# Graph layers 2 and 3: dense units from the first group of edges, and two of five row splits ahead of the first addition

### Which function is being tuned?

```python
edge_index = jnp.stack([src, dst])                       # 106250 edges, 6250 nodes, rows of 256 float32
x = x + _L0_gnn_ref(_layernorm(x), edge_index, edge_weight, ...)   # two aggregations: layers 0 and 1
x = x + _L0_ffn_ref(_layernorm(x)[None], ...)[0]                   # 2 of 8 experts
x = x + _L1_gnn_ref(_layernorm(x), W1, b1, W2, b2, edge_index)     # layers 2 and 3, below
x = x + _L1_ffn_ref(_layernorm(x)[None], ...)[0]                   # top-1 of 8 experts

def _L1_gnn_ref(x, W1, b1, W2, b2, edge_index):
    ...
    norm = dinv[src] * dinv[dst]
    def gcn_conv(h, W, b):
        m = (h @ W)[src] * norm[:, None]
        return jax.ops.segment_sum(m, dst, num_segments=n) + b
    x1 = gcn_conv(x, W1, b1)
    x1 = x1 / jnp.maximum(jnp.linalg.norm(x1, axis=-1, keepdims=True), 1e-12)
    x2 = gcn_conv(x1, W2, b2)
    return x2 + x
```

### What was edited?

The list `MADE`, which says how many units have been begun by a group, starts four groups earlier with a slightly lower rate: before, groups 3, 4, 5 held 2, 2, 2 units, and now two units belong to "group -1" and two or three to every group from 0 on, so that TensorE begins with unit 0 behind product 0. The last units fall to about the same group (112). The one-hots of the first two units and the splits 0 and 1 stand ahead of the loop's first addition on VectorE; splits 2, 3 and 4 stand behind the additions of groups 0, 1 and 2.

```diff
-MADE = [min(UNITS + 1, max(0, g - 3) * 9 // 4) for g in range(-4, NGK + 1)]
+MADE = [min(UNITS + 1, max(0, g + 1) * 13 // 6) for g in range(-4, NGK + 1)]
...
                 for g in range(AHEAD):
                     load_spots(g)
                     choose(g)
+                if layer >= 2:
+                    if layer == 2:
+                        for n in units_of(-1):
+                            choose_unit(n)
+                    for u in range(2):
+                        split_rows(layer, u)
...
                         for n in units_of(g):
                             if layer == 2 and n < UNITS:
                                 choose_unit(n)
-                        if g < PARTED:
-                            split_rows(layer, g)
+                        if g + 2 < PARTED:
+                            split_rows(layer, g + 2)
```

### What does the profiler show before the change?

How to read it: one execution, slowest core, us unless ns; L and a number is a source line. 1 busy time by engine, 2 the same in 40 slices (tenths; PEclk the granted TensorE clock), 3 DMA queues, 4 the chain that set the end, 5 groups by cost and what they waited for, 6 DMA issues and landing times.

```text
span 5098.1 us, 66689 instructions
## 1 busy us (share of the span) xinstructions
PE 4030.7 (79%) x20960; PEld 3183.8 (62%) x20961; DVE 2913.8 (57%) x7680; ACT 1403.8 (28%) x3894; POOL 3401.7 (67%) x5696
## 2 busy tenths in 40 slices
PE   6886666665656667777877997999996888887999
PEld 6764444444445556666765765888885777764666
DVE  7868555555547766666665456877665332244344
ACT  6714222222232222222222331343331000033221
POOL 7877777777767787777774002777776777754222
PEclk8959777777677888888787998999998999998999
DMA  3343433333333323333332002455554554445221
GB/s 92 82 112 97 143 97 97 96 97 97 97 92 86 87 85 89 90 89 89 89 89 74 23 15 69 145 152 152 149 152 142 165 159 141 140 142 171 78 84 56
DMA packets 337544, 535.39 MB, mean 105 GB/s; under 512 B 91587, under 2 KB 246452, under 8 KB 337186
## 3 DMA queue, kind: packets, MB, share of 16 engines
q0 software_dynamic: 133168, 361.15, 25.5%
q1 hardware_dynamic: 196902, 163.10, 10.4%
q10 hardware_dynamic: 7118, 6.83, 0.4%
HBM read 439.58 MB, written 94.26 MB: 105 GB/s over the span
## 4 chain that ended last, share of the span: by engine, by line
POOL 56%; PE 20%; issue 16%; DVE 4%; ACT 2%; DMA 1%; DVEq 0%; ACTq 0%; SPq 0%; POOLq 0%
POOL WORK L924 45%; POOL PAUSE L905 10%; PE PSA L1497 4%; PE PSA L1483 4%; PE PSA L1384 3%; PE PSA L1400 3%; PE PSA L1052 2%; ACT ACC L1547 1%; PE PSA L1102 1%; DVE WORK L2462 1%; POOL slots_x L997 1%; DVE ACC L1939 1%; DMA WORK<-tab,SRC 1%; PE PSA L1095 0%; DVE ACC L2113 0%
## 5 line engine op out<-in xcount | busy, mean ns | idle before, releaser
L924 POOL DMA_INDIRECT WORK<-tab,SRC x2504 | 2410.3, 963 | 1117.7 <-issue 668.0
L1102 PE MATMUL PSA<-WORK,XIN 128*128 128x256 f32 x3032 | 968.7, 476 | 503.9 <-DMA WORK<-tab,SRC 256.5
L1102 PEld LDWEIGHTS PSA<-WORK,XIN 128*128 128x128 f32 x3032 | 689.8, 238 | 699.8 <-issue 329.7
L2113 DVE TENSOR_TENSOR ACC<-ACC,PSA 64x256 f32 x1296 | 542.2, 418 | 832.9 <-PE PSA L1102 808.4
L1102 PE MATMUL PSA<-WORK,XT 128*128 128x256 f32 x1976 | 614.3, 466 | 276.6 <-ACT XT L1580 168.1
L1102 PEld LDWEIGHTS PSA<-WORK,XT 128*128 128x128 f32 x1976 | 437.7, 233 | 399.1 <-issue 197.8
L905 POOL MEMSET PAUSE<- 128x128 bf16 x2592 | 544.4, 210 | 112.3
L1250 PE MATMUL PSA<-WORK 128*128 128x256 bf16 x2730 | 354.6, 274 | 3.0 <-DVEq L2404 3.0
L1250 PEld LDWEIGHTS PSA<-WORK 128*128 128x128 bf16 x2730 | 268.5, 99 | 36.6 <-issue 3.2
L2287 DVE TENSOR_TENSOR PRD<-DIE,WORK 128x4 f32<-128x4 f32 x186 | 30.6, 165 | 433.5 <-DMA WORK<-tab,SRC 433.0
L2086 DVE TENSOR_TENSOR XIN<-PSA,DST 128x512 f32<-128x512 f32 x392 | 265.5, 679 | 4.0 <-issue 1.9
(11 more groups left out here) (512 smaller groups left out, 6913.2 us busy)
## 6 DMA issues: line engine op xcount, KB each, us to landing
WORK<-tab,SRC POOLq DMA_INDIRECT x2504, 2.8
unit_counts_d<-WORK SPq DMA_DIRECT2D x245, 128.0 KB
WAX<-unit_counts_d SPq DMA_DIRECT2D x140, 128.0 KB
ACC<-in_L_ffn_w SPq DMA_DIRECT2D x16, 1024.0 KB
WORK<-unit_counts_d SPq DMA_DIRECT2D x105, 128.0 KB, 2.2
tab<-WORK SPq DMA_DIRECT2D x98, 128.0 KB
slots_x<-FILL SPq DMA_DIRECT2D x4, 2080.0 KB, 22.2
ACC<-slots_x SPq DMA_DIRECT2D x8, 910.0 KB
```

Source lines behind the costliest of these rows:

```text
L924: po.indirect_dma_start(out=rows[:, 0:width], out_offset=None, in_=tab[:, :], in_offset=bass.IndirectOffsetOnAxis(ap=SRC[:, c:c + 1].bitca ...
L1102: last = pe.matmul(PS[h][:, 0:D], chosen[:, j * P:(j + 1) * P], rows[:, 0:D], start=(j == 0), stop=(j == Q - 1))
L2113: return ve.tensor_tensor(rows, rows, PS[h][half, 0:D], ALU.add)
```

### How long did it take before?

| what | value |
|---|---|
| median of 3 runs | 5099.25 us (5096.72 to 5102.27) |
| profiled execution | 5099.75 us, its span 5098.1 us |
| busy: PE, DVE, POOL | 79%, 57%, 67% |
| chain that ended last, by engine | POOL 56%, PE 20%, issue 16%, DVE 4% |
| of it the gathers' line L924, the pauses' L905 | 45%, 10% |
| layer 2, first gather, end of the last | 3146.93 us, 3830.72 us |
| layer 3: first gather; the landing of the last on the chain begins | 3848.73 us; 4530.18 us |
| PE busy in 3185 to 3205, 3300 to 3400, 4000 to 4100 us | 13.03 of 20, 100 of 100, 87.89 of 100 us |
| granted TensorE clock in 3165 to 3185, 3185 to 3205, 3205 to 3240 us | 0.59, 0.73, 0.95 |
| POOL busy in 3300 to 3400, 4000 to 4100 us | 78.78, 78.77 of 100 us |
| DVE, the one-hots of one unit (L2377, L2380) | 0.41 and 0.67 us |

### What was expected?

The prediction took GpSimd's gathers to bound layers 2 and 3, without slack. It summed 11 us (layer 2 wait), 1 (slow clock) and 3 (layer 3 wait) to 15 us, giving 5114 us, range 5106 to 5122 us.

### What happened to the run time?

The edit hardly moved the run time (+0.3%).

The changed kernel took 5115.37 us (median of 11 runs, 5109.68 to 5121.87), the kernel before 5099.83 us beside it (11 runs, 5092.14 to 5104.11). The ratio is 1.003, with a 95% interval of 1.002 to 1.0039: slower by about 15.5 us. The profiled execution of after took 5114.39 us, its span is 5112.7 us.

A forecast was written before the change was run, and what follows sets the result against it.

The forecast's parts named there:

- GpSimd's gathers set the pace: Layers 2 and 3: gathers follow one another with only issue gaps, about 5.9 us a group, 6.2 in layer 2's opening.
- TensorE's idle time in the opening costs nothing: Openings of layers 2 and 3: units moved into TensorE's idle time shorten nothing, a gain of zero.
- The order in TensorE's queue: Layer 2 opening: product 3 follows unit 4 and the last split, ends near 3202 us; gather 7 starts 11 us late.
- the slow clock: Layer 2 opening: TensorE's low clock may add 1 or 2 us before it keeps pace; 1 entered the sum.
- Layer 3: Layer 3 opening: product 3 at 3895 to 3897 us against gather 7 at 3892.75, so 3 us late.
- The load of the first rows: Layer 3 opening: the load before the splits was estimated to end at about 3858 us.
- the 3.4 to 6.6 that the sum had allowed: After the last split: unit 4 takes 1.5 to 2.8 us and product 3 takes 1.9 to 3.8.
- The layer 2 term: Layer 2 opening: gather 7 starts 11 us late, plus 1 us for TensorE's low clock.
- The strongest way to the other side: Openings: product 3 in time, splits stop stretching gathers (some 3 us a layer), giving 5093 us; chance of faster 0.05.

### Why was the prediction right?

The main cause: TensorE does its matmuls in the order of the program, and the new list of units puts dense unit 4 ahead of product 3, the matmuls over the rows gathered for group 3. Unit 4 needs the last of VectorE's five splits of the first rows, so product 3 came late, and with it the place in the ring of four groups that the gather of group 7 (gather 7) on GpSimd waits for. Gather 7 waited 10.28 us in layer 2 and 6.93 us in layer 3, and the layers grew by 10.02 and 7.02 us. The kernel went from 5099.83 to 5115.37 us. With the splits moved alone it took 5101.09 us, as before; with units 0 to 3 and the splits as early as in the change, and unit 4 behind product 4, it took 5099.34 us, and product 3 ran ahead of the last split; with one unit a group later it took 5108.23 us, and the wait moved to gather 8; with 6.4 us added to the last split it took 5128.45 us, 13.1 us more than the change. The other causes considered, additions held up by the early splits and a cost of the early units themselves, do not give these times.

- **GpSimd's gathers set the pace, and early units shorten nothing.** It was predicted that TensorE's idle time in the opening costs nothing. That holds: in the kernel with four units still early and no gather waiting for TensorE over 1.36 us, the time was 5099.34 us against 5099.66 us, no gain. The median distance from group to group is 5.86 to 5.88 us in both layers of all six kernels that were run.
- **The order in TensorE's queue.** It was predicted that in layer 2 product 3 ends behind unit 4 and the last split, near 3202 us on the scale of the trace of before, with gather 7 11 us late and 1 or 2 us more for the slow clock. Product 3 released the gather at 3197.49 us in an execution that came to layer 2 3.36 us earlier, so at 3200.85 us on that scale, and the wait was 10.28 us. Nothing was lost behind it: the next gathers had only issue gaps. The Trainium skill, "Perfetto Trace Analysis", section "Per-instruction lifecycle: what the profiler-reported window actually captures", says that TensorE's instruction queue has only a limited reordering, weight loads ahead of matmuls in flight, and the other engines none. By that rule a matmul can't pass a stopped one; the trace agrees, since no matmul ran in the 7.03 us before unit 4, though product 3 had its rows and its place in PSUM.
- **Layer 3 was under-sized.** 3 us were predicted, 6.93 came. Two terms were too small. The load of the first rows was put, by an estimate that no row of before shows, at 9.3 us behind the layer's first gather (3858 against 3848.73); the first split waited for it until 11.5 us behind (3866.57 against 3855.07), so 2.2 us more. And from the fifth split's end to gather 7 it took 6.2 us (3900.01 to 3906.19), near the slow end of the 3.4 to 6.6 that the sum had allowed: the granted clock was 0.50 in the first 3 us of it and 0.57 in the next three, and product 3 took 3.40 us. The layer 2 term was 1.7 us too large (12 for 10.28). The two waits of the profiled execution make 17.2 us, where 15 were forecast; that the medians differ by 15.5 us is closer to the sum than its terms are, which is luck.
- **No gain from gathers that VectorE stretches less.** The strongest way to the other side needed product 3 in time, and the splits no longer stretching the gathers beside them. Neither came. In the first six periods of layer 2 the gathers lost 2.7 us over the 5.86 us a group after the change and 2.6 us before, in layer 3 3.2 and 2.9. Where product 3 was in time (unit 4 behind product 4) they lost 2.7 and 3.9 us, so that way too nothing was gained. A stretched gather of after, beside a split:

```profile
3169.61 1.62 POOL L924 DMA_INDIRECT WORK<-tab,SRC  x1 [0.30 <-issue]
```

  An undisturbed one takes 0.95 us. The Trainium skill, "SBUF — State Buffer", section "Who interferes with whom", says that VectorE and GpSimd share a pair of ports, which a VectorE cast in a two-port mode holds as a lock. The trace agrees in that gathers are longer where splits run; which of the split's operations did it, no run here shows. In these kernels moving splits moved this cost and did not remove it.

### What carries over to other kernels?

Before work is moved into the idle time of an engine that works in order, list what each moved piece waits for: one piece with a late input stops everything behind it, also the pieces that free another engine's buffers. Here a ring of four groups gave gather 7 14 us of slack, and the wait of one unit for one split took all of it and 10 us more. Where the pacing engine has no slack, as GpSimd here, a wait in its opening is not won back later (the two layers kept all of theirs to their ends), and filling idle time elsewhere gains nothing.

### What was not expected of the hardware?

The early units raised TensorE's granted clock in the opening of layer 2. Busy times by window, of before and then of after (PE, PEld, DVE, ACT, POOL, clock, DMA share, GB/s):

```profile
3146.00:3186.00 40.00, 17.63 (x42) 12.50 (x42) 30.99 (x64) 2.03 (x4) 31.30 (x50) 0.59 0.42 126
3186.00:3206.00 20.00, 12.84 (x61) 9.21 (x60) 19.05 (x46) 3.40 (x6) 15.96 (x26) 0.76 0.39 113
```

```profile
3146.00:3186.00 40.00, 19.16 (x84) 13.48 (x84) 37.37 (x70) 4.44 (x8) 32.15 (x50) 0.72 0.47 144
3186.00:3206.00 20.00, 13.44 (x90) 11.35 (x91) 13.96 (x38) 3.73 (x8) 7.70 (x16) 0.83 0.25 72
```

The granted clock was 0.72 against 0.59 in the first window and 0.83 against 0.76 in the second (1 is the higher of TensorE's two levels, 2.4 GHz, and 0.5 the lower). The two traces stand 3.36 us apart, though. With the windows of after moved by as much, the first still has 0.71, with 72 matmuls for 42 in nearly the same busy time (16.28 us; the added ones are dense, at the same clock about half as long each), and the second has 0.76, as before. So only the first shows a difference.

The clock did not last over the waits. In after it was 0.50 from 3189.0 to 3192.5 us, while TensorE stood still for the fifth split, and 0.50 in the next 2.5 us, in which it summed unit 4; then it rose, to 0.88 from 3195.0 to 3197.5 us, and product 3 took 2.15 us. Before, product 3 came elsewhere in the opening and took 3.78 us, so the two are no measure of the change. None of this bought time, since the gathers set the pace. In the second window of the table the 10.28 us wait shows as POOL's 7.70 us of busy time against 15.96.
